# Four small-row weight loads issued from ScalarE's queue instead of SyncE's

**Trace summary.** How to read it: one execution, slowest core, us unless ns; L and a number is a source line. 1 busy time by engine, 2 the same in 40 slices (tenths; PEclk the granted TensorE clock), 3 DMA queues, 4 the chain that set the end, 5 groups by cost and what they waited for, 6 DMA issues and landing times.

```text
span 801.1 us, 14015 instructions
## 1 busy us (share of the span) xinstructions
PE 741.5 (93%) x3692; PEld 611.9 (76%) x3692; DVE 676.8 (84%) x2060; ACT 417.7 (52%) x1122; POOL 509.2 (64%) x578
## 2 busy tenths in 40 slices
PE   8898869999989989998999899989999899988998
PEld 6786658787778878787878787877788787876876
DVE  6899787888898889888888988888978898888795
ACT  2324565557455755566555655566457455653321
POOL 0764477657766677766775777578657776664720
PEclk9999989999999999999999999999999999999999
DMA  8230012000210022002100210012000210020002
GB/s 262 114 105 2 0 54 66 14 1 14 80 41 0 0 65 65 0 0 65 52 13 0 65 52 13 0 37 68 26 0 0 84 34 0 2 106 1 1 27 79
DMA packets 25986, 32.25 MB, mean 40 GB/s; under 512 B 5849, under 2 KB 14425, under 8 KB 25442
## 3 DMA queue, kind: packets, MB, share of 16 engines
q1 hardware_dynamic: 25376, 30.83, 12.3%
q10 hardware_dynamic: 578, 1.05, 0.3%
HBM read 27.67 MB, written 4.19 MB: 40 GB/s over the span
## 4 chain that ended last, share of the span: by engine, by line
PE 53%; DVE 28%; issue 11%; ACT 4%; POOL 2%; DMA 1%; DVEq 1%; ACTq 0%; SPq 0%
PE bank L1106 17%; PE bank L1165 16%; PE bank L1072 4%; DVE sm L812 4%; PE bank L1128 4%; PE bank L1149 4%; DVE rot L791 3%; ACT prob L554 3%; DVE rot L782 3%; DVE wo_lo L861 2%; PE bank L1136 2%; DVE sm L805 2%; DVE prob L820 2%; DVE pT_hi_lo L826 2%; DVE oT_lo L832 2%
## 5 line engine op out<-in xcount | busy, mean ns | idle before, releaser
L380 POOL TENSOR_TENSOR pT_hi_lo<-pT_hi_lo,side 128x256 fp32r<-128x256 f32 x256 | 187.1, 752 | 119.4 <-DVE pT_hi_lo L826 119.4
L554 ACT ACTIVATE prob<-sm,nmax 128x128 f32<-128x128 f32 x256 | 101.2, 396 | 205.1 <-DVE sm L812 205.1
L373 POOL TENSOR_TENSOR swap<-swap,rope 128x512 f32<-128x512 f32 x80 | 105.8, 1323 | 95.9 <-ACT swap L528 95.9
L820 DVE TENSOR_SCALAR prob<-prob,rinv 128x128 f32<-128x128 f32 x256 | 123.4, 523 | 4.5
L528 ACT ACTIVATE swap<-bank 64x512 f32<-64x512 f32 x160 | 95.1, 594 | 11.2 <-PE bank L1106 8.6
L390 POOL TENSOR_TENSOR q_lo<-rot,q_hi 128x512 fp32r<-128x512 f32 x64 | 84.7, 1323 | 7.2 <-ACT q_hi L536 7.2
L1165 PE MATMUL bank<-wo_hi,oT_hi 128*128 128x512 f32 x256 | 79.7, 435 | 0.3 <-DVE x L839 0.3
L812 DVE TENSOR_TENSOR sm<-sm 128x128 f32<-128x128 f32 x128 | 79.4, 620 | 0.0
L1106 PE MATMUL bank<-xnT_hi,wq_hi 128*128 128x512 f32 x256 | 72.3, 395 | 6.5 <-DVE rot L782 5.3
L1106 PE MATMUL bank<-xnT_hi,wq_lo 128*128 128x512 f32 x256 | 72.7, 396 | 0.9 <-POOL wq_lo L365 0.9
L1106 PE MATMUL bank<-xnT_lo,wq_hi 128*128 128x512 f32 x256 | 73.5, 390 | 0.0
(11 more groups left out here) (148 smaller groups left out, 1746.9 us busy)
## 6 DMA issues: line engine op xcount, KB each, us to landing
raw<-in_L_attn_wq SPq DMA_DIRECT2D x32, 256.0 KB, 2.9
raw<-in_L_attn_wo SPq DMA_DIRECT2D x32, 256.0 KB, 2.7
x<-in_L_attn_x SPq DMA_DIRECT2D x4, 512.0 KB, 8.0
raw<-in_L_attn_wk SPq DMA_DIRECT2D x8, 256.0 KB, 2.7
raw<-in_L_attn_wv SPq DMA_DIRECT2D x8, 256.0 KB, 2.7
out<-x SPq DMA_DIRECT2D x8, 256.0 KB, 2.0
raw<-in_L_ffn_W_base ACTq DMA_DIRECT2D x4, 256.0 KB, 5.5
wb_keep_hi<-q_hi SPq DMA_DIRECT2D x1, 1024.0 KB, 4.8
```

Source lines behind the costliest of these rows:

```text
L373: nc.gpsimd.tensor_tensor(w, w, tab, ALU.mult).then_inc(t2_done, 1)
L380: last = nc.gpsimd.tensor_tensor(pT_both[:, :, blk, h, :], both.bitcast(F32), side[:, blk - 1, :].unsqueeze(1).broadcast_to([P, 2, P]), AL ...
L554: last = nc.scalar.activation(prob[:, s % 2, lo:hi], sm[:, s % 2, lo:hi], ACT.Exp, bias=nmax[:, s % 2, i:i + 1], scale=-1.0, accum_out=rsu ...
L820: last = nc.vector.tensor_scalar(prob[:, s % 2, lo:hi], prob[:, s % 2, lo:hi], rinv[:, s % 2, i:i + 1], None, ALU.mult)
```

**Timings so far.**

| What | Value |
|---|---|
| Median of 3 runs (lowest, highest) | 802.96 us (801.49, 803.36) |
| The profiled execution | 802.96 us, span 801.1 us |
| PE, DVE, ACT, POOL busy | 93%, 84%, 52%, 64% |
| Mean granted TensorE clock | 0.979 |
| lora_B issues on SyncE, shortest, median, longest | 0.469, 1.894, 4.714 us |
| lora_B transfers, issue to landing | 2.7 to 8.9 us |
| VectorE begins the low part of lora_A | 11.12 us (chain: 11.20) |
| PE transposes lora_B | 21.84 us |
| Masks and rope tables issued | 13.18 to 14.70 us |
| First attention weights issued; copied by ScalarE | 14.75 us; 30.24 us |

**Reference program.**

```python
def ffn(x, W_base, b_base, W_router, lora_A, lora_B):   # lora_B: (8, 512, 16)
    xf = x.reshape(-1, 512)
    probs = softmax(xf @ W_router.T)
    w = ...                                             # top 2 of 8, normalised
    h = einsum('td,erd->ter', xf, lora_A)
    lora_out = einsum('ter,eor,te->to', h, lora_B, w) * 2.0
    return x @ W_base.T + b_base + lora_out

x = x + 0.5 * ffn(layernorm(x), ...)
x = x + attn(layernorm(x), wq, wk, wv, wo)              # 32 heads, 8 kv heads, window 128
x = x + 0.5 * ffn(layernorm(x), ...)
```

**Patch.** The four transfers of lora_B, each 128 partitions by 8 experts in rows of 16 floats (64 bytes), are issued from ScalarE, behind W_base and ahead of the bias, instead of from SyncE behind x. Sources, destinations and semaphores stay.

```diff
@@ block.sync
                 if i == 0:
                     sp.dma_start(raw[:, 4, :], lora_a.rearrange("e r d -> (e r) d")).then_inc(la_landed, 16)
                     sp.dma_start(rot[0:EXPERTS, 1, :], w_router).then_inc(la_landed, 16)
-            lbv = rot[:, 0, :].rearrange("p (c e r) -> p c e r", c=OUT // P, e=EXPERTS)
-            for c in range(OUT // P):
-                sp.dma_start(lbv[:, c, :, :], lora_b[:, c * P:(c + 1) * P, :].rearrange("e p r -> p e r")).then_inc(lbr_landed, 16)
             sp.dma_start(mask[:, :], mask_in).then_inc(tables_landed, 16)
@@ block.scalar
             for c in range(OUT // P):
                 act.dma_start(raw[:, c, :], wbv[:, c, :]).then_inc(w_landed[c], 16)
+            lbv = rot[:, 0, :].rearrange("p (c e r) -> p c e r", c=OUT // P, e=EXPERTS)
+            for c in range(OUT // P):
+                act.dma_start(lbv[:, c, :, :], lora_b[:, c * P:(c + 1) * P, :].rearrange("e p r -> p e r")).then_inc(lbr_landed, 16)
             act.dma_start(b_stage, b_base.rearrange("(a n) -> a n", a=1)).then_inc(b_landed, 16)
```

**Forecast.** The order of each engine's own stream was taken to bind the first 16 us; 3.0 us of late ScalarE start and 0.8 of clock made 3.8, so 803.0 + 3.8 = 806.8 us, range 804.2 to 809.8.

**After the run.** New time over old: 1.0106, so slower.

The changed kernel took 810.51 us (809.56 to 811.89, 4 runs) against 802.23 us before (800.88 to 803.36, 4 runs): 8.3 us more, a ratio of 1.0106 with a 95% interval of 1.0088 to 1.0126.

What follows compares the result with a forecast made beforehand.

Steps and rivals of the forecast that it cites:

- The place of the loss: First 16 us, ScalarE's own stream: lora_B issues ahead of its first instruction start its first copy near 14.0, 5.0 us later.
- the freed SyncE: SyncE's queue after lora_B leaves: nothing urgent stands behind, first used after 30 us, so freeing it brings the chain nothing.
- The length of the issues: Four lora_B issues on ScalarE: 9.10 us as on SyncE, up to 1.5 less behind 1 MB instead of 2 MB.
- The rival in the prediction: ScalarE's issues take 0.47 us each, ready by 6.8, before 9.02: no loss, 802.8 us; chance of same 0.17.
- The slack on the way to the chain: VectorE needs ScalarE's result only at 11.20, so about 3.4 us of the 5.0 reach the chain; 3.0 taken.
- the bias issue: On ScalarE behind lora_B: 0.75 us, so the issues end at 12.50.
- The clock: PE nearly idle from 12.1 to about 15.5: a dip in granted clock costs 0 to 1.5 us, 0.8 taken.
- The carry to the end: After the start nothing is pinned to absolute time, so 3.8 us carry to the end.

**Why the direction was right and the size was wrong.**

**The main cause of the measured outcome.** The four transfers of lora_B held ScalarE's stream from 2.65 to 14.89 us, ahead of its first work. Its first copy out of PSUM started at 17.38 us instead of 9.02, VectorE and PE stood still for it, and nothing later made that time good. With no transfer moved, and ScalarE merely made to wait until its first copy came at 14.95 us (5.93 late), the kernel took 5.5 us more than before; the change has it 8.36 late and took 8.3 us more.

**The place of the loss, right.** The prediction put the loss in ScalarE's own stream, behind issues that SyncE could bear, and expected nothing from the freed SyncE. The loss came where it said. SyncE issued the tables at 4.09 instead of 13.18 us and the first attention weights at 10.87 instead of 14.75, and the chain gained nothing from it. That the freed SyncE would also cost something was left out, see the next step.

**The length of the issues, wrong; this is the step that failed.** The prediction took the 9.10 us that the issues had held SyncE, laid them to waiting for room behind 2 MB of x, and allowed a saving of up to 1.5 us since ScalarE's queue had only 1 MB ahead; in its sum it took 0.4 of that, which leaves 8.7. They took 12.24 us. The length of the own queue alone was the wrong measure. It did decide when the rows began to move, near 8 us, when W_base was through. But how fast they moved then was set by what the other queue carried at the same time: from 8 to 14 us the two took turns, 354, 386 and 348 packets on SyncE's queue against 350, 385 and 351 on ScalarE's, so each 64-byte row waited for one packet of some 2 KB. On SyncE's queue lora_B had gone behind x, with the other queue almost empty, at 2196 packets in 2 us. And the change itself fed the competition: the tables that had stood behind lora_B now went beside it. The prediction had put the freed SyncE at nothing; with SyncE's tables and later transfers held back until ScalarE's first copy, the issues took 9.83 us and the kernel 807.08 us instead of 810.51. Of the 3.5 us that the issues took beyond the 8.7 put in, 2.4 are thus the freed traffic of SyncE; the other 1.1 fell in the time when W_base and x were under way, and no run splits them further.

**The rival in the prediction, wrong by the same step.** It supposed the shortest issue seen, 0.47 us, for each of four. Only the first took that (0.46); the others took 2.08, 5.27 and 4.34. With only two transfers on ScalarE the third issue, the 2 KB bias, took 4.32 us, and the kernel 804.07 us against 802.6, in part by the low clock told below.

**The slack on the way to the chain, right.** The prediction let 1.6 us of ScalarE's delay vanish, because VectorE was busy until 11.20. Measured: 8.36 us late at ScalarE's first copy, 7.0 late at PE's first router matmul (12.64 to 19.65), so 1.4 us vanished. Table load and warm-up activation took 1.4 us from the end of the issues to the first copy, put at 1.51; the bias issue 1.03, put at 0.75.

**The clock, right in kind, its size luck in part.** The prediction took 0.8 us, within 0 to 1.5. PE ran nothing from 11.7 to 19.65 us, the granted clock was 0.50 from 16 to 26, and the delay grew from 7.0 us at the router to 8.2 at the bias copy (23.54 to 31.77): 1.2 us. The same dip grew the delay by 2.1 us in the kernel with only two transfers moved, where it met most of the 24 dense matmuls (8.29 us instead of 6.07), and by 0.2 in the kernel with ScalarE merely held, where it was nearly over by then (5.80 us). The prediction averaged the clock over a stretch and did not ask which matmuls a dip would meet. What the dip costs in the whole time no run shows: with PE kept busy by extra matmuls while ScalarE was held the kernel took 806.66 us against 808.12, but the bias copy came 0.3 us later and not earlier, and the ranges overlap.

**The carry to the end, right.** The delay was 8.2 us at the bias copy, 7.8 at the first matmul of the attention, and 8.3 by the medians of the runs. In the four other kernels the delay at the attention and the loss of the medians agree within about 1 us. With the measured terms the sum is 7.0 + 1.2 = 8.2, and 802.2 + 8.2 = 810.4, against 810.51. The loss forecast was 3.8 us. The 4.5 that were missing are 3.5 of issues (12.24 where 8.7 had been put in), 0.3 of the bias issue, 0.2 of slack, 0.4 of clock, and 0.1 left over. The 0.4 is the growth of the delay laid to the clock, which no run isolates.

**What to carry to other kernels.**

An engine that computes should issue no transfer of many small rows ahead of its first work: here a single issue of 1024 rows held its stream for up to 5.27 us. When such a transfer is moved to another queue, cost it by what the other queues carry at that time, packet against packet and not byte against byte (here about 180 rows per us beside SyncE's traffic, about 1100 without), and ask what the freed queue will now send beside it. What is issued next on that queue can pay too: a 2 KB transfer took 4.32 us. And a late start can cost more than its length where the clock falls meanwhile: with two transfers moved, 0.9 us at the router became 3.0 at the bias copy.

**What the runs showed of the hardware that was not expected.**

- Two hardware queues shared the DMA engines packet for packet from 8 to 14 us: from 10 to 12 us, 385 packets of 64 bytes passed beside 386 of some 2 KB. With the other queue idle one queue moved 3049 packets in 2 us.
- A 2 KB issue took 4.32 us behind two transfers of 1024 rows each, and 0.58 to 0.75 us where they were on another engine's queue. The Trainium skill, "DMA: Bandwidth & Descriptors", Issuing engines are not separate DMA queues, calls the time to initiate a DMA usually small beside the DMA itself. Here it was not small: the longest issue took 5.27 us, for a transfer that landed 14.7 us after the issue began.
- The clock was not lost at once: after PE's last transpose at 11.7 us it was still 1.00 from 12 to 14 us, 0.94 from 14 to 16, and 0.50 from 16 to 26. It was 1.00 again from 26 to 28 us, after PE had worked since 19.65.
- With ScalarE held, its table load ran at 3.33 us although the activation that it serves had a wait ahead of it in the program that ended at 14.8 us.
